# Written-out experts, earlier refills and reordered joins in an AdaLN block with attention and eight experts

**Profiler page.** The page is one execution under the profiler, slowest core; times in us unless marked ns, Lnnn a source line. Parts: engine busy times, 40 slices in busy tenths (PEclk is TensorE's granted clock), DMA queues, the critical chain, the costliest instruction groups (busy, mean ns, idle before and its releaser), DMA issues. The chain is left out here.

```text
span 1356.8 us, 29404 instructions
## 1 busy us (share of the span) xinstructions
PE 1264.6 (93%) x9884; PEld 807.4 (60%) x9884; DVE 1006.3 (74%) x1862; ACT 685.1 (50%) x1312; POOL 631.8 (47%) x706
## 2 busy tenths in 40 slices
PE   5778999999999999888999899999999999999997
PEld 3336666666666666665656466656656556665665
DVE  4668777777777777555455777988787788879888
ACT  3466666666666666544334443543443444344442
POOL 3245555555555554455265234335323433535776
PEclk9679999999999999999999999999999999999999
DMA  6342222222222232001000100010010003000132
GB/s 193 95 108 67 67 68 64 63 66 66 66 65 60 58 107 60 21 9 48 0 1 1 47 1 1 1 48 2 1 35 16 1 2 109 1 1 24 44 90 94
DMA packets 81974, 63.49 MB, mean 47 GB/s; under 512 B 7328, under 2 KB 76864, under 8 KB 81728
## 3 DMA queue, kind: packets, MB, share of 16 engines
q1 hardware_dynamic: 81856, 61.95, 16.2%
HBM read 44.99 MB, written 16.81 MB: 46 GB/s over the span
## 5 line engine op out<-in xcount | busy, mean ns | idle before, releaser
L1561 PE MATMUL bank<-h2h,gu_h 128*128 (+2 forms) x640 | 188.9, 295 | 17.0 <-DVE hf_e L1211 15.3
L1232 DVE TENSOR_REDUCE mx<-bank 128x4 f32<-128x1024 f32 x128 | 155.8, 1218 | 45.4 <-PE bank L1611 44.5
L1561 PE MATMUL bank<-h2h,gu_l 128*128 (+2 forms) x640 | 188.0, 294 | 0.0
L1561 PE MATMUL bank<-h2l,gu_h 128*128 (+2 forms) x640 | 188.0, 294 | 0.0
L715 POOL TENSOR_TENSOR kst<-q,qst 128x512 f16<-128x512 f32 x80 | 92.8, 1160 | 199.3 <-ACT qst L1013 196.5
L795 ACT ACTIVATE prob<-bank 128x1024 f32<-128x1024 f32 x128 | 130.4, 1019 | 101.0 <-PE bank L1627 100.8
L1929 PE MATMUL bank<-dn_h,qst 128*128 128x256 f16 x640 | 175.8, 275 | 2.9 <-POOL kst L715 2.8
L1929 PE MATMUL bank<-dn_h,kst 128*128 128x256 f16 x640 | 175.6, 274 | 0.0
L1929 PE MATMUL bank<-dn_l,qst 128*128 128x256 f16 x640 | 175.6, 274 | 0.0
L563 POOL TENSOR_TENSOR hid_el<-hf_e,hid_eh 128x256 f16<-128x256 f32 x128 | 86.5, 676 | 150.5 <-ACT hid_eh L785 148.6
L715 POOL TENSOR_TENSOR kst<-hT,qst 128x512 f16<-128x512 f32 x80 | 93.7, 1172 | 119.3 <-ACT qst L1013 119.2
(11 more groups left out here) (233 smaller groups left out, 3286.2 us busy)
## 6 DMA issues: line engine op xcount, KB each, us to landing
qst<-q_scratch SPq DMA_DIRECT2D x96, 64.0 KB, 2.9
kst<-k_scratch SPq DMA_DIRECT2D x96, 64.0 KB, 3.1
xa<-in_x SPq DMA_DIRECT2D x16, 256.0 KB, 2.8
staged<-in_gate_t SPq DMA_DIRECT2D x8, 512.0 KB, 4.2
staged<-in_up_t SPq DMA_DIRECT2D x8, 512.0 KB, 5.0
staged<-in_down_t SPq DMA_DIRECT2D x8, 512.0 KB, 5.9
xr<-in_x SPq DMA_DIRECT2D x16, 256.0 KB, 2.7
residual<-xr SPq DMA_DIRECT2D x16, 256.0 KB, 2.2
```

The lines of the kernel that those rows point to most:

```text
L1232: dve.tensor_reduce(mx[:, :, odd, col:col + 2].rearrange("p t i -> p i t"), bank[:, 0:2, :].rearrange("p i (t s) -> p i t s", t=TT), AX.X, ...
L1561: mm = pe.matmul(dst, w, a, start=(i == 0), stop=(i == len(terms) - 1))
```

**Timings so far.**

| what | value |
|---|---|
| median of 3 runs | 1351.98 us |
| the profiled execution, its own time | 1358.58 us |
| its span | 1356.8 us |
| TensorE busy | 1264.6 us (93%) |
| VectorE, ScalarE, GpSimd busy | 1006.3, 685.1, 631.8 us |
| TensorE busy from 600 to 640 us | 32.59 of 40 us |
| granted clock from 620 to 640 us; from 600 to 620 and 640 to 680 us | 0.91; 1.00 |
| TensorE waits from 740 to 800 us | 3.8 us |
| VectorE's joins (L1446) on the chain that ended last, from 1339.55 us | 4.33 us |

**Task.**

```python
h = layernorm(x) * (1 + ca) + sa
x = x + ga * attention(h)            # 16 heads of 16, softmax over 256 keys
h = layernorm(x) * (1 + cb) + sb
probs = softmax(h @ router_w.T)      # 8 experts
w = top_p_weights(probs, 0.9)
for e in range(8):
    g = silu(h @ gate_w[e].T)        # 256 -> 512
    u = h @ up_w[e].T
    out = out + ((g * u) @ down_w[e].T) * w[:, e:e + 1]
x = x + gb * out
```

**Change tried.**

- Experts 3 to 7 are written out; the loop over e = 1 to 3 is gone on all engines.
- The sums of expert 3's weights are made by GpSimd before its first token combinations go on. The refill of the second weight place for expert 3 (three quarters of a piece each) moves from block 7 to block 3, that of the down weights to block 5; the first place stays in block 7.
- In the last pass of stage one, two gate-and-up pieces of expert 2 stand in front of the last down projection, VectorE splits the weights for pieces 2 and 3 and the down weights ahead of it, and the share that the down projection adds moves into block 0. One early piece uses bank 4 in place of bank 0.
- VectorE's shares of expert 2's last block go one at a time into the first two units of expert 3.
- In expert 7 `finish` runs one tile ahead from unit 8 on, and the four joins of the window before the last follow the last gated product.

```diff
@@ -288,7 +288,9 @@
...
-            return 0 if isinstance(c.n, int) and c.n > B and slot % 2 else 5
+            if not isinstance(c.n, int) or c.n <= B or slot % 2 == 0:
+                return 5
+            return 4 if c.n == B + 3 else 0
...
@@ -313,15 +315,11 @@
...
-        def run_combined(engine, step):
-
-            for m in range(NW):
-                step(0, m)
-            with engine.Fori(1, WIN - 1) as e:
+        def run_combined(step):
+
+            for e in range(WIN):
                 for m in range(NW):
                     step(e, m)
-            for m in range(NW):
-                step(WIN - 1, m)
...
@@ -476,7 +474,8 @@
             load_next(EARLY + 1)
-            with sp.Fori(1, WIN) as e:
+            for e in range(1, WIN):
+                wait(sp, s["ww_lo"], 2 * IJ * e)
                 wait(sp, s["dw_lo"], IJ * e)
...
@@ -680,9 +679,9 @@
...
             combine_tokens(0)
+            combine_weights(0)
             for i in range(1, 5):
                 combo_low(i, 0)
-            combine_weights(0)
             for m in range(1, NW - 1):
...
@@ -721,11 +720,15 @@
...
                     if is_last(e):
-                        finish(IJ * m + j)
+                        u = IJ * m + j
+                        if u <= IJ * 2:
+                            finish(u)
+                        if IJ * 2 <= u < UNITS - 1:
+                            finish(u + 1)
                     elif m == 2 and j == 0:
...
-            run_combined(pool, step)
+            run_combined(step)
             low_halves(WIN - 1, NW - 1, IJ - 1)
...
@@ -954,9 +957,9 @@
...
-            def refill_gu(piece):
-
-                for staged_part, hi, _, parts in refilled(piece):
+            def refill_gu(piece, slots=(0, 1)):
+
+                for staged_part, hi, _, parts in [refilled(piece)[i] for i in slots]:
                     act.activation(hi.rearrange("p (g m) -> p g m", g=parts), staged_part[:, :, piece * P:(piece + 1) * P],
...
@@ -982,16 +985,18 @@
...
                         combo_high(j + 1, blk // 2 - 1)
-                    if blk == NB - 1:
+                    if blk == 3:
                         if j == 0:
...
                             act.wait_ge(s["sums_ready"], 4)
-                        refill_gu(j)
-                if blk == NB - 1:
-                    act.wait_ge(s["dn_in"], 16 * (EARLY + 2))
-                    act.wait_ge(s["ye_done"], TT * EARLY * B)
-                    for j in range(IJ):
+                        refill_gu(j, (1,))
+                    if blk == 5:
+                        if j == 0:
+                            act.wait_ge(s["dn_in"], 16 * (EARLY + 2))
+                            act.wait_ge(s["ye_done"], TT * EARLY * B)
                         refill_dn(j)
+                    if blk == NB - 1:
+                        refill_gu(j, (0,))
...
@@ -1061,7 +1066,7 @@
...
-            run_combined(act, step)
+            run_combined(step)
             for half in range(2):
...
@@ -1277,6 +1282,10 @@
...
                 gated_piece(q, 1)
+                if first_time(q, B + 3):
+                    first_late(2)
+                    first_late(3)
+                    split_dn(0, EARLY)
                 if first_time(q, -1):
...
@@ -1322,7 +1331,8 @@
...
                 maxima(q, 5)
-                second_share(b4)
+                if not first_time(q, B + 3):
+                    second_share(b4)
                 gated_piece(q, 5)
...
@@ -1354,11 +1364,6 @@
...
                     first_late(1)
-                if first_time(q, B + 3):
-                    first_late(2)
-                    first_late(3)
-                    split_dn(0, EARLY)
-
             run_stage_one(dve, iteration)
...
@@ -1372,9 +1377,9 @@
...
-            def refill_gu(piece, count):
-
-                for i, (staged_part, hi, lo, parts) in enumerate(refilled(piece)):
+            def refill_gu(piece, count, slots=(0, 1)):
+
+                for i, (staged_part, hi, lo, parts) in enumerate([refilled(piece)[i] for i in slots]):
                     wait(dve, s["ww_hi"], count + i + 1)
...
@@ -1396,13 +1401,16 @@
...
                         first_share(blk - 1, j - 1)
+                    if blk == 3:
+                        refill_gu(j, j, (1,))
+                    if blk == 5:
+                        refill_dn(j, j)
                     if blk == NB - 1:
-                        refill_gu(j, 2 * j)
+                        refill_gu(j, IJ + j, (0,))
+                    if blk == 0 and j == 0:
+                        second_share(Batch((B - 1) // 2, 1))
                 if blk > 0:
                     first_share(blk - 1, IJ - 1)
-                if blk == NB - 1:
-                    for j in range(IJ):
-                        refill_dn(j, j)
...
@@ -1449,16 +1457,12 @@
...
                 if is_first(e) and m == 0:
-                    if place == "inside" and j < 2:
-                        first_share(NB - 1, 2 * j)
-                        first_share(NB - 1, 2 * j + 1)
+                    if j < 2:
+                        first_share(NB - 1, 2 * j + (place == "behind"))
                 elif is_last(e) and m == NW - 1:
...
                     last_shares(NW - 2, tiles)
-                    if j == 3:
-                        for b in (0, 1) if place == "inside" else (2, 3):
-                            joined(NW - 2, b, "middle_out")
                 else:
...
@@ -1511,9 +1515,12 @@
...
             dve.wait_ge(s["hf_ready"], IJ * NB)
-            run_combined(dve, step)
+            run_combined(step)
             gated(WIN - 1, NW - 1, IJ - 1, 1)
+            for b in range(4):
+                joined(NW - 2, b, "middle_out")
+            dve.wait_ge(s["middle_out"], 4)
             last_shares(NW - 1, range(WT))
...
@@ -1578,6 +1585,8 @@
...
                         wait(pe, s["hfe_ready"], CHUNKS * a.n + i - 1)
+                        if which == 4:
+                            pe.wait_ge(s["tq_ready"], KD * B)
                     tokens = bass.ds(S * a.n, S)
...
@@ -1585,6 +1594,23 @@
...
                     mm.then_inc(s["gue_done"], 1)
+
+            def gate_up(blk, j):
+                done = IJ * blk + j
+                if blk == 0:
+                    wait(pe, s["wgu_l"], IJ * EARLY + j + 1)
+                    pe.wait_ge(s["max_done"], PAIRS * B)
+                    pe.wait_ge(s["exp_done"], PAIRS * B)
+                    pe.wait_ge(s["hfe_ready"], CHUNKS * (B - 1) + 6)
+
+                wait(pe, s["hf_ready"], done - 1)
+                tokens = slice(TB * blk, TB * (blk + 1))
+                for g in range(2):
+                    mm = product(bank[:, 2 * (j % 2) + g, :],
+                                 lambda k: (gu_h[:, 0, j, (g * KD + k) * P:(g * KD + k + 1) * P],
+                                            gu_l[:, 0, j, (g * KD + k) * P:(g * KD + k + 1) * P]),
+                                 lambda k: (h2h[:, k, tokens], h2l[:, k, tokens]), KD)
+                mm.then_inc(s["gu_done"], 1)
...
@@ -1794,6 +1820,10 @@
...
                 gate_up_piece(q, 3)
+                if first_time(q, B + 3):
+
+                    gate_up(0, 0)
+                    gate_up(0, 1)
                 second_down(0)
...
@@ -1824,20 +1854,6 @@
...
-            def gate_up(blk, j):
-                done = IJ * blk + j
-                if blk == 0:
-                    wait(pe, s["wgu_l"], IJ * EARLY + j + 1)
-
-                wait(pe, s["hf_ready"], done - 1)
-                tokens = slice(TB * blk, TB * (blk + 1))
-                for g in range(2):
-                    mm = product(bank[:, 2 * (j % 2) + g, :],
-                                 lambda k: (gu_h[:, 0, j, (g * KD + k) * P:(g * KD + k + 1) * P],
-                                            gu_l[:, 0, j, (g * KD + k) * P:(g * KD + k + 1) * P]),
-                                 lambda k: (h2h[:, k, tokens], h2l[:, k, tokens]), KD)
-                mm.then_inc(s["gu_done"], 1)
-
             def down(blk, t):
...
@@ -1853,7 +1869,8 @@
...
                 for j in range(IJ):
-                    gate_up(blk, j)
+                    if blk > 0 or j > 1:
+                        gate_up(blk, j)
                     if blk > 0 and j > 0:
...
@@ -1876,7 +1893,7 @@
...
                 if m == 0:
-                    wait(pe, s["ww_lo"], 2 * IJ * e + 2 * (j + 1))
+                    wait(pe, s["ww_lo"], IJ + j + 1 if is_first(e) else 2 * IJ * e + 2 * (j + 1))
                 if is_first(e) and j == 0:
...
@@ -1945,9 +1962,8 @@
...
-            pe.wait_ge(s["hfe_ready"], CHUNKS * B)
             run_first_late(first_step)
-            run_combined(pe, step)
+            run_combined(step)
             down_part(WIN - 1, NW - 1, IJ - 2, range(WT))
```

**Forecast.** TensorE was taken to bound the kernel, so only its idle time could be won: 3.4 + 2.5 + 4.0 + 2.3 = 12.2 us, of which 11 kept; 1351.98 - 11 = 1341 us, range 1336 to 1346.

**Effect.** Run time went down by 1.0%.

The changed kernel takes 1338.74 us (median of 4 runs, 1337.31 to 1340.81); the kernel before, timed beside it, 1351.27 us (1348.94 to 1352.66). The ratio is 0.990, with a 95% interval from 0.9878 to 0.9922: 12.5 us less, between 10.5 and 16.5. The profiled execution took 1337.31 us, its span is 1335.6.

A forecast was written before the change was run, and what follows sets the result against it.

The forecast's parts named there:

- TensorE bounds the kernel, and only its idle time can be won: Whole kernel: TensorE is busy for 1264.6 of 1356.8 us, and the change removes none of its products.
- Handover: Around the last early down projection: two 512-token pieces fill TensorE's 3.92 us wait and VectorE's splits run earlier; 3.4 us won.
- The loss of up to 1 us to the added share: At the third piece after the last early down projection: the added share takes back up to 1 us of its earlier start.
- First units of expert 3: First seven-product units: 3.8 us of idle behind VectorE's refills; moving these to blocks 3 and 5 counts 2.5 us in the sum.
- the 3.8 us of listed waits: First seven-product units: TensorE's idle of 1.86 us and smaller pieces, 3.8 us together, behind a VectorE full of refills.
- Experts: Experts' loop: two stalls, booked on a refill but read as the loop's jump back, go with the loop; 4.0 us won.
- End: Last hidden piece: 4.3 us of joins on VectorE's chain make TensorE wait 2.8 us; with joins behind it, 2.3 us won.
- 1.2 us taken off, for GpSimd's weight sums beside VectorE: GpSimd's weight sums now run beside VectorE's work, which doubled one split's time (1.35 for 0.68 us); 11 of 12.2 us kept.
- Slower, if the written-out code came too late: Twelve written-out windows: a 2.54 us stall in each (30.5 us), less the other 8 us, gives 1374 us; slower 0.04, held unlikely.

**Why the time came out as forecast, and which steps missed.**

The forecast was 1341 us, from 12.2 us of gains less about 1 us of caution; the change measured 12.5 us (1351.27 to 1338.74). The main cause is idle time of TensorE, busy for 93% of the span before, that went at three places: the jumps back of the experts' loop (6.5 us when the loop is put back), the handover from the early experts to expert 2 (4.7 us) and the refills at the start of expert 3 (4.3 us). These differences come from medians of few runs, timed in another set of runs than the changed kernel, and add up to 15.5 us, inside the upper part of the change's interval (10.5 to 16.5). Taken against the kernel before of their own set they are 5.3, 3.6 and 3.1 us, 12.0 together. That the sum came so near is in part luck: three terms were too small, and the fourth was too large and rested on a wrong cause.

**TensorE bounds the kernel, and only its idle time can be won.** Right. Between the disturbed places every stretch is the same to 0.1 us in all kernels: 28.61 us from window 3 to the next window 0.

**Handover, 3.4 us forecast for filling TensorE's 3.92 us wait before the last early down projection.** Right in mechanism, a little small. Two pieces of expert 2 fill the 3.92 us wait, the down projection runs at full rate, and the third piece is held back by ScalarE, whose table load starts only behind the down projection. It started 8.6 us earlier in the trace, 4.5 of it the unchanged start of the execution; 4.0 us is left, where 4.3 was forecast. The loss of up to 1 us to the added share didn't come, as VectorE was through with it before the fourth piece's turn. With the handover alone put back the kernel took 1343.46 us, 4.7 more.

**First units of expert 3, 2.5 us forecast of 3.8 us of waits behind the refills.** Right in cause, too small. (The forecast's words say that 2.5 us are left of the waits; its sum takes them as won.) With the refills alone put back the kernel took 1343.01 us, 4.3 more, and showed the waits of 0.70, 0.39 and 1.86 us again; two more, of 0.4 us each, did not come back and are not the refills'. The step that was mis-sized is the 3.8 us of listed waits: the stretch up to window 3 of expert 3 shrank by 4.5 us, and 0.7 us more lay ahead of its mark. Short gaps are in no list of waits; a steady stretch beside the disturbed one shows them.

**Experts, 4.0 us forecast for two stalls at the first products of experts 5 and 6.** The reading was right and its price too low. The profile of the kernel before books the stall that ends at 988.63 on a refill that had been ready since 983.75; the forecast took it for the loop's jump back, and so it was: with the loop back on four engines the kernel took 1345.25 us, 6.5 more, on TensorE alone 1343.1 us, 4.4 more. What the forecast left out is what a stall brings with it. With the loop on TensorE alone the jump cost 1.04 us at the first product and 1.66 us more at the third, and with what follows the boundary took 3.0 us longer, of which 0.9 was made good in the next three windows. Each of the two stalls ended 2.7 us after a 16 KB packet of instructions had started on DMA queue 8 (at 971.03 and 974.16 us, products at 973.75 and 976.88), and the written-out code has no such packet there. The trace of the kernel before has such a second stall too, 1.12 us at 1110.08, which was not counted. And there the matmuls behind the 2.54 us stall took up to 0.63 us in place of 0.38, at the lower clock level (1.2 GHz). The Trainium skill, "Advanced Engine Details and Errata", section Control Flow Timing, gives about 51 ns for a branch and 108 ns for one with a compare; the 3.0 us per jump measured here are far more. The same page, section ISA Cache, says that the instruction cache (128 KB on TensorE) has lines of 16 KB, 256 instructions, and "Only 2 cache lines!". The trace agrees with the 16 KB, the size of each packet. It does not bear out two lines as TensorE's bound: stage one's loop has 1489 recorded instructions of TensorE a pass, and no instruction packet is seen from 265 to 475 us, with two jumps back at least, while the experts' loop, 1609 a pass, loads eight or nine packets in each. Whether it is the length that decides, and at which length, no run here shows.

**End, 2.3 us forecast.** This step failed: "Joins of 4.3 us on VectorE's chain hold back the last hidden piece", and "the joins fit beside the last down products". What held it back was GpSimd's `finish` of the last tile. GpSimd started its own part of the hidden piece 2.1 us late behind it, and the joins beside it took 3.43 us for two, 1.28 us without it. With `finish` one tile ahead and the joins left in their old place TensorE's wait fell from 3.1 to 1.0 us, and the stretch from expert 7 to the end got 2.4 us shorter in the traces; the times (1339.36 us without, 1337.77 with, in two different sets of runs) are too near each other to show it. Moving the joins lost about 1 us again (1337.77 to 1338.74; 1.3 us by the traces): TensorE ended 0.9 us earlier, but the joins then stand in front of the last shares, and the tail behind TensorE grew from 5.1 to 7.2 us. So the whole end is worth 1.2 us by the traces, half of what was forecast. The forecast had named the joins and not `finish`. The Trainium skill, "GPSIMD Engine Reference", section Specifications, says that GpSimd shares its SBUF interfaces with VectorE and that VectorE's operations with two SBUF inputs contend. The trace agrees: the joins read two SBUF tiles and went from 0.64 to 1.7 us each.

**1.2 us taken off, for GpSimd's weight sums beside VectorE.** Not seen. From 640 to 680 us, in expert 2, TensorE is busy for 40.00 of 40 us in the changed kernel, and from 700 to 760 us it has no wait at all.

**Slower, if the written-out code came too late.** It didn't: the experts written out repeat 86.98 to 87.00 us for three windows and 28.61 us for the boundary, with no stall at the places where the code had looped.

**What to carry to other kernels.**

A loop around a long body isn't free on an engine that bounds the kernel, if each pass loads its code anew: look for instruction packets in the view of the DMA queues around the jump, and at the first instructions of each pass; if the releaser that the profile infers was done long before, put the loop back or take it out on that engine alone to get the price. Size a disturbance by its stretch against a steady stretch of the same work, not by the listed waits. Before two-input VectorE work is moved off a chain, see whether GpSimd runs beside it: taking that away can be worth more than the move, and moved work must not land ahead of the last results.

**What the runs showed of the hardware.**

- A jump back of TensorE's loop over the experts cost 3.0 and 3.1 us at the boundary, in two jumps that repeat to 0.02 us, and 0.9 us of each was made good behind it. Its two stalls each ended 2.7 us after a 16 KB packet of instructions had started.
- Written-out code loads too, one 16 KB packet for some 260 recorded instructions of TensorE (11 packets on queue 8 from 856 to 1087 us, experts 4 and 5), without a wait at experts' boundaries. Stage one's loop (1489 a pass) loads none from 265 to 475 us.
- A wait of 2.98 us in front of the same product was followed by full-rate products in some kernels and by half-rate ones in others, though the program is the same there. The row is 0.38 us long in the changed kernel, and in the kernel with the loop on TensorE:

```profile
626.47 0.59 PE L1577 MATMUL bank<-h2h,gu_h 128*128 128x512 f16 x1 [2.98 <-DVE hT L1407]
```

  Three of the six kernels with this handover show the long form (0.58 or 0.59 us), and from the early piece to expert 3's third product they took 1.1 to 1.3 us more (134.45 to 134.73 against 133.39 us). After its first 100 us the kernel before had four such dips of the granted clock, at 625, 990, 1239 and 1348 us, each behind a wait of 2.1 to 3.9 us; the profiled execution of the change had none until its last product had ended.
- Unchanged code at the start of the program took between 608.98 and 613.83 us up to the same product in the eight profiled executions. Between before and after the whole difference is there within the first 100 us (the first router product at 97.2 and at 91.9 us), while the granted clock comes up. It is as large as the handover's term, so one pair of spans can't size such a term.
